# A gate that writes its rows by the token's remainder modulo four, so that two loops of matmuls load packed weights

## The diff under test

`GB` and `SQ` keep their size, but a row of theirs is now ordered by the remainder of the token modulo four: first the 128 tokens of slot 0, then those of slot 1, and so on. The gate writes into that order, by reading both of its inputs through a view that puts the remainder ahead of the quotient. The square keeps the order of the gate. The two loops of matmuls then take 128 neighbouring elements as weights.

```diff
-        GB = sb("GB", [P, 2, M, BLK])
-        SQ = sb("SQ", [P, M, BLK])
+        GB = sb("GB", [P, 2, M, S, P])
+        SQ = sb("SQ", [P, M, S, P])
...
-                dve.tensor_tensor(GB[:, i % 2, :, k * P:(k + 1) * P], YT[:, c % 2],
-                                  ZT[:, c // 2 % 4, :, c % 2 * P:(c % 2 + 1) * P], ALU.mult).then_inc(gate_ready, 1)
+                by_class = lambda rows: rows.rearrange("p m (q s) -> p m s q", s=S)
+                dve.tensor_tensor(GB[:, i % 2, :, :, k * P // S:(k + 1) * P // S], by_class(YT[:, c % 2]),
+                                  by_class(ZT[:, c // 2 % 4, :, c % 2 * P:(c % 2 + 1) * P]), ALU.mult).then_inc(gate_ready, 1)
...
-                act.activation(SQ[:, :, e * PT:(e + 1) * PT], GB[:, i % 2, :, e * PT:(e + 1) * PT], ACT.Square)\
+                act.activation(SQ[:, :, :, e * PT // S:(e + 1) * PT // S], GB[:, i % 2, :, :, e * PT // S:(e + 1) * PT // S], ACT.Square)\
                     .then_inc(sq_ready, 1)
...
-                        mm = pe.matmul(SS_B[:, s:s + 1], SQ[:, m, tokens_of(s)], ONES[:, 0:1],
+                        mm = pe.matmul(SS_B[:, s:s + 1], SQ[:, m, s, :], ONES[:, 0:1],
                                        start=(m == 0), stop=(m == M - 1))
...
-                        mm = pe.matmul(O_B[:, s * D:(s + 1) * D], GB[:, i % 2, m, tokens_of(s)], WO[:, m, :],
+                        mm = pe.matmul(O_B[:, s * D:(s + 1) * D], GB[:, i % 2, m, s, :], WO[:, m, :],
                                        start=(m == 0), stop=(m == M - 1))
```

## What the kernel has to compute

```python
x = x + attn_a(layernorm(x))     # Mamba-2 block (4 heads of 64, state 64), then an MLP of 512
x = x + ffn(layernorm(x))        # linear 128 -> 128 with inputs and weights rounded to FP6 in blocks of 32
x = x + attn_b(layernorm(x))     # long convolution over blocks of 512 tokens, by FFT
x = x + ffn(layernorm(x))
```

```python
y = rmsnorm(y * silu(z), norm_w)     # the gate, then the mean of squares over the 256 features
return y @ W_out                     # 256 -> 128
```

## Where the time went without the edit

| what | value |
|---|---|
| median of 3 runs | 257.79 us (255.76 to 259.15) |
| the profiled execution, its own time | 258.75 us |
| its span, core 3 (the slowest) | 256.8 us |
| spans of the 8 cores | 246.1 to 256.8 us |
| busy: TensorE / its weight loads / VectorE | 198.9 / 159.8 / 189.9 us |
| busy: ScalarE / GpSimd | 131.9 / 98.7 us |
| weight loads of L1667 and L1679 together | 30.5 us, 128 loads |
| gate L856, square L1215 | 7.4 us in 16, 5.0 us in 8 |

### Profiler output for the unedited kernel

One profiled execution on the slowest core, in us unless ns is written; L12 is line 12 of the kernel. 1 busy time (PEld: TensorE's weight loads), 2 busy tenths in 40 slices (PEclk: granted clock), 3 DMA queues, 4 the chain that ended last, 5 costly groups with the idle time before them and its releaser, 6 DMA issues.

```text
span 256.8 us, 3955 instructions; the slowest of 8 cores (246.1 to 256.8 us)
## 1 busy us (share of the span) xinstructions
PE 198.9 (77%) x1173; PEld 159.8 (62%) x1173; DVE 189.9 (74%) x525; ACT 131.9 (51%) x385; POOL 98.7 (38%) x122
## 2 busy tenths in 40 slices
PE   0518689888996999999999999999995966150404
PEld 0505467656884689588977777787993856150403
DVE  2206675998379597997898993857977967699882
ACT  1105867996325530977439864828565555420031
POOL 5020341140388096596342607067318244200042
PEclk9999999996599786999979999689957697955575
DMA  4492474000451402202102100020000000000001
GB/s 124 120 201 67 130 169 84 0 0 3 115 139 22 104 0 61 65 0 92 33 18 67 42 1 3 0 83 3 0 0 1 1 3 0 0 0 0 0 1 41
DMA packets 13461, 11.51 MB, mean 45 GB/s; under 512 B 3712, under 2 KB 10048, under 8 KB 13376
## 3 DMA queue, kind: packets, MB, share of 16 engines
q1 hardware_dynamic: 12256, 11.19, 17.6%
q10 hardware_dynamic: 1184, 0.08, 0.4%
HBM read 10.93 MB, written 0.33 MB: 44 GB/s over the span
## 4 chain that ended last, share of the span: by engine, by line
PE 36%; DVE 20%; issue 20%; POOL 10%; DMA 6%; ACT 5%; SPq 1%; DVEq 0%; POOLq 0%; ACTq 0%
DMA FW<-in_L_attn_b_W_dram 6%; DVE XC L743 4%; PE bank L1617 3%; PE bank L1703 3%; PE bank L1716 3%; PE bank L1568 3%; PE bank L1652 2%; POOL rs L521 2%; PE bank L1655 2%; PE bank L1501 2%; PE bank L1739 2%; DVE ES L807 2%; PE bank L1578 2%; PE bank L1679 2%; PE bank L1829 1%
## 5 line engine op out<-in xcount | busy, mean ns | idle before, releaser
L743 DVE SCALAR_TENSOR_TENSOR XC<-XR,CW,XC 128x256 f32<-128x256 f32 x48 | 29.3, 677 | 7.6 <-ACT XC L1165 7.6
L498 POOL TENSOR_TENSOR WX<-XN,DWT 128x512 f32<-128x512 f32 x8 | 9.8, 1229 | 39.9 <-ACT XN L1201 39.9
L807 DVE TENSOR_TENSOR_SCAN ES<-rows,MK 128x512 f32<-128x512 f32 x16 | 21.8, 1365 | 0.0
L1748 PE MATMUL bank<-reg,G 128*128 128x128 f32 x64 | 12.1, 364 | 9.8 <-ACT reg L1291 9.8
L1748 PEld LDWEIGHTS bank<-reg,G 128*128 128x128 f32 x64 | 11.5, 277 | 10.1 <-issue 10.1
L1247 ACT ACTIVATE reg<-bank,B 128x256 f32<-128x256 f32 x32 | 14.1, 475 | 6.8 <-PE bank L1703 6.8
L1568 PE MATMUL bank<-UT,WBC 128*128 128x256 f32 x64 | 16.6, 406 | 0.0
L1679 PE MATMUL bank<-WO,GB 128*128 128x128 f32 x64 | 16.2, 439 | 0.0
L1703 PE MATMUL bank<-reg,W 128*128 128x256 f32 x64 | 15.6, 398 | 0.0
L1652 PE MATMUL bank<-MT,XDT 128*64 128x128 f32 x128 | 15.6, 326 | 0.0
L1679 PEld LDWEIGHTS bank<-WO,GB 128*128 128x128 f32 x64 | 15.3, 329 | 0.3 <-issue 0.3
(11 more groups left out here) (197 smaller groups left out, 539.7 us busy)
## 6 DMA issues: line engine op xcount, KB each, us to landing
rows<-decay_rows SPq DMA_DIRECT2D x16, 256.0 KB, 3.7
rows<-decay_rows SPq DMA_DIRECT2D x32, 64.0 KB, 3.6
X<-in_tokens_dram SPq DMA_DIRECT2D x4, 256.0 KB, 7.8
reg<-in_pos_dram SPq DMA_DIRECT2D x1, 512.0 KB, 14.4
G<-in_dft_dram SPq DMA_DIRECT2D x1, 512.0 KB, 8.8
W<-in_L_attn_a_mlp_w_dram SPq DMA_DIRECT2D x2, 256.0 KB, 4.2
rows<-in_idft_dram SPq DMA_DIRECT2D x1, 512.0 KB, 3.3
WI<-in_L_attn_a_W_in_dram SPq DMA_DIRECT2D x1, 322.0 KB, 5.4
```

Source lines behind the costliest of these rows:

```text
L743: ins = dve.scalar_tensor_tensor(out=dst, in0=XR[:, u, m, k:k + PT], scalar=CW[:, m, k:k + 1], in1=dst, op0=ALU.mult, op1=ALU.add)
L807: dve.tensor_tensor_scan(ES[:, :, :].rearrange("p h t -> p (h t)"), DAR[:, c % 4, :], IDENT4, 0.0, ALU.mult, ALU.add).then_inc(es_ready, 1)
L1748: mm = pe.matmul(DFT_B[e][:, r, g * P:(g + 1) * P], G[:, 2 * e + g, r, :], N3[:, 2 * e + g, :], start=True, stop=True)
```

## On the chip

Change in run time: -1.1%.

The changed kernel takes 255.38 us (median of 20 runs, 251.56 to 261.0), the kernel before 257.93 in runs between them. The ratio of the compared runs is 0.989, with a 95% interval of 0.984 to 0.994: 1.1% faster, 2.9 us, where 3.8 had been forecast. A ratio compares only undisturbed runs, in which neither die had fallen behind at a lower clock, while a median takes in all runs, so the two can differ. The profiled execution took 258.14 us, with core 2 the slowest at 256.1. Its cores 2 and 3 ran at mean clocks of 0.78 and 0.80, so core 0 (248.2 us at 0.88) and core 4 (249.5 at 0.87) are read here.

What follows compares the result with a forecast made beforehand. TensorE was taken as the limit from 83.4 to 194 us (busy 110.4 of 110.6), VectorE soon after. Loads' 5.8 us less the gates' 2.0 made 3.8, so 254.0 us; own range 250.5 to 257.3, 8 in 10 249.0 to 258.5.

Steps and rivals of the forecast that it cites:

- the prediction's own lower bound: Both changed load loops: if the clock stays at half, packed spacing is 208 ns and they save next to nothing.
- the prediction's walk: VectorE's queue, asking at each wait for TensorE how much is given back: 5.8 us, less 2.0 for gates.
- 5.8 us from the loads: VectorE's waits for TensorE in blocks 0 to 2: 1.60, 0.77, 0.51, 0.87 and 2.05 us given back.
- 2.0 for the gates: Gate multiply on VectorE: 0.22 us dearer each, nine of 16 in full stretches, so 2.0 us lost.
- (3), the clock: TensorE behind the two load loops: the half clock would go, saving 0.7 us a block, 2.8 us in all.
- the 1.00 from 95 to 99 us: TensorE's clock: a granted 1.00 at 95 to 99 us was set down as a sign of the forecast.
- rival C: TensorE pausing after each block: clock falls of ten microseconds, 5 us each, make it 5.3 us slower, 263; chance 0.08.
- new falls between 130 and 158 us: TensorE's clock: new falls there were set down as a sign that the forecast is wrong.
- Block 3: Rows there wait for GpSimd's gate root, which starts only after VectorE's quantisation: nothing comes back.
- A: Waits on the slowest core, if like core 0's 4.1 us: more comes back, say 250.5 us; chance 0.28.
- B: Waits move to ScalarE and GpSimd and the gates eat the rest: nothing comes back, 257 to 258 us; chance 0.14.
- D: Changed weight loads on TensorE get no faster, leaving the gates' 2.0 us alone: 259.8 us; chance 0.02.

Runs made afterwards that it cites:

- `gate_only`: Kernel before with the changed gate and square, but weights still loaded at a step of four (wrong tokens): ratio to before 1.003 (0.995 to 1.011).
- `stepped_write`: Changed kernel with the gate reading both inputs packed and writing its output at a step of 128 elements: ratio to before 0.990 (0.986 to 0.995).
- `loads_only_again`: Kernel before with packed weight loads only, gate and square unchanged (wrong tokens), second set on another chip: 254.86 us, ratio to before 0.986.

## Afterwards

### Why the prediction was right in sum, and where a step was not

**Loads, right at full clock.** 192 ns, 16 instructions in 1.84 and 2.03 us; TensorE's busy time over the span is 184.8 us on core 0 for 199.9, 15.1 less where 18 were taken (182 forecast). At half clock the prediction's own lower bound holds, a packed spacing of 208 ns: that is the 3.4 to 3.8 us of L1680, once on 14 of 20 cores. In `gate_only` the loads of the same 128 columns are back at 328 ns. The Trainium skill's rule, a load's time by its columns alone ("TensorE: Matmul & The Clock Gate", section "LDWEIGHTS (loading the stationary operand)"), is contradicted by that a second time.

**Gate, right in size.** 620 ns at the median, 0.20 us more than before, and 16 of them 11.0 us for 7.4, 0.22 us each as taken; the marker of 650 was a little high. The size rested on a growth over 8 elements of another operation, and `stepped_write` shows that packed inputs do not save it, so some luck is in it. On the path the gates cost 0.9 us between s and h where 1.3 were counted. In whole runs the step from `loads_only_again` (0.986) to the change (0.991) is 1.3 us for 2.0, which these intervals do not tell apart.

**What comes back, by the three pieces.** With core 3 as the base, the prediction's walk says for s to A 1.60 + 0.77, less two gates, 1.9 us; for A to B 0.51 + 0.87, less three, 0.7 us; for B to h 2.05 less one, 1.8 us; three more gates ahead of s, 0.7 us, made it 3.8.

| piece | forecast | measured, clock held in it | mean of 20 cores against mean before |
|---|---|---|---|
| s to A | -1.9 | -1.5 (28.8 for 30.3) | -1.1 |
| A to B | -0.7 | -1.0 (34.6 for 35.6) | +0.7 |
| B to h | -1.8 | -1.2 (35.2 for 36.4, 3.4 us at half in it) | -0.9 |
| sum | -4.4 | -3.7 | -1.3 |

So the walk through the waits was sound where the clock holds, 3.7 us for 4.4, within 0.6 us in each piece. (The kernel before, the other side of that column, has its own 6.8, 3.4 and 13.7 us of half clock.) In the mean only 1.3 us of it arrive.

**Where the sum owes something to luck.** The prediction's sum was 5.8 us from the loads less 2.0 for the gates. By the ratios of whole kernels the loads alone give 3.5 us (1.6 to 5.5), and the gates' price is put at 1.3, not told from 2.0. The term of 5.8 was too large, and it is covered in part by a price that may have been too large as well; 2.9 came out where 3.8 was forecast.

**The step that failed is (3), the clock.** I took it that the half clock goes with the strided loops. In sum much of it does go, 23.8 to 13.0 us between s and h. But behind the first loops it stays on many cores: 11 of 20 have half clock between s and A. On core 0 it stands from 85.5 to 89.0 us, within L1680; the 1.00 from 95 to 99 us, the sign set down in advance, lies some 12 us behind s there and says nothing of the loops, since every core starts them at another time. And TensorE, now ahead, pauses for VectorE and GpSimd, and falls stand behind those pauses in places that had none. In A to B 13 of 20 cores have 6.8 us of it, where seven of the eight before had 3.4. This is the mechanism of rival C, in the very stretch that it named, and the sign that I had set down for it (new falls between 130 and 158 us) appeared. What kept C from deciding is its size: it supposed ten microseconds at half for 5 us, twice; measured are 3.4 or 6.8 us for 1.5 to 3.1, once in the middle piece. What the falls took shows between the last two columns of the table: 3.7 us where the clock holds, 1.3 in the mean. A fall costs less before, since strided loads keep their pace of 220 ns at either level, while packed ones go from 111 to 208. With the same 3.4 us of half clock, A to B is 36.1 us after and 35.6 before.

**Block 3, right.** From the last load of L1668 to h it is 7.1 us before and 9.1 after: TensorE is 2 us ahead, the rows are not, and the wait for GpSimd's root stays at 1.24 us.

**The rivals.** A (8.3 us without a price for the gate) did not come: core 0's wait of 4.1 us went, yet falls of the clock took part of it back. B (nothing back) is excluded by the interval, which ends at 0.994. D fell with the first row.

### What to carry over

When an engine that was full gets ahead, ask what it does while it waits: here TensorE's new pauses brought falls of the clock that cost up to 3.1 us of a piece where the freed work was worth 1.0. Ask of a change of layout which engine has room for it: with the sort in VectorE's gate the kernel gained 1.1%, with one in a copy on ScalarE 2.8% (2.0 to 3.6, from two runs), though the sort is not shown to be the whole difference. And compare landmarks between kernels, with the clock beside each piece, before trusting one total; but take landmarks on one engine, as one on the engine that has got ahead moves by itself.

### What the runs showed of the hardware

- FP32 at a step of four elements in SBUF costs each engine something else. At full clock TensorE's weight load goes from 192 to 328 ns and the spacing from 111 to 221. At half clock the strided spacing stays, while the packed one is 208 ns, so that little is left between them (L1680: 3.4 to 3.8 us packed, 4.1 strided). VectorE's multiply of 256 elements goes from 420 ns to between 606 and 620, nearly the same for one stepped input, two, or a stepped output (there a step of 128). ScalarE's pass over 512 elements goes from 625 to 1136 ns, but from PSUM the stepped read is free (591 ns).
- Keeping TensorE busy with spare matmuls took the falls away and gave the shortest cores of all (241.8 and 241.9 us), yet the kernel was slower than before the change, by 1.2 and 2.9%: a whole die, or two of its cores, stood at a granted clock of 0.81, and at that clock the added matmuls held up the work behind them (5.95 us of them at the last turn).
